# More filler products on TensorE, in three places of a fused encoder kernel

## The edit

`keep_busy` of the text stage gets an argument: how many of the layer's units must have their keys copied out of bank 5 before it may write there. Layer 0 gets eight products ahead of its first scores by key. Behind the last feed-forward product five become eleven, and two behind the transposes become four. In the tail each of the two `back_x` calls gets one filler behind each of its first three outputs, and two come ahead of `tail_d_transposed`. A text filler is 128x128 by 512 columns in float16; the tail's has the same shape.

```diff
-                def keep_busy(l, n):
-
-                    pe.wait_ge(s_ke, B * (l + 1))
+                def keep_busy(l, n, copied=B):
+
+                    pe.wait_ge(s_ke, B * l + copied)
                     for _ in range(n):
                         nc.tensor.matmul(bank[5][:], weights.qkv[:, l % 2, 0, 0:P], weights.qkv[:, l % 2, 0, 0:512], start=True, stop=True)
...
                     attn_x_transposed(g + 2)
+                    if l == 0:
+                        keep_busy(l, 8, 2)
                     scores_by_key(g, 0)
                     scores_by_key(g, 2)
...
                         keep_busy(l, 4)
                         ffn2(g + 3)
-                        keep_busy(l, 5)
+                        keep_busy(l, 11)
                         pe.wait_ge(f_g, 2 * (g + 2) + 2)
                         front.to_channels(pe, 0, bank[3], bank[4])
-                        keep_busy(l, 2)
+                        keep_busy(l, 4)
...
                                 last = nc.tensor.matmul(out, zn_i[:, s, lo:hi], d_tok[0:N_IMG, 2 + s, :], start=False, stop=True)
+                                if s + m < 2:
+                                    keep_busy(pb[3], 1)
                         last.then_inc(K["x"], 1)
...
                     back_token_logits(NPAIR - 1)
+                    keep_busy(pb[3], 2)
                     tail_d_transposed(NPAIR - 1)
                     keep_busy(pb[3], 2)
                     back_x(NPAIR - 1)
```

## The computation

```python
h = tok(x)                                     # 16x16 patches of the shifted image -> LayerNorm -> 192 channels, 36 rows
h = concat([h, txt(x_txt, mask)], axis=1)      # 4 layers on 128 text rows: 12 heads in a band of +-64, GELU feed-forward
h = h + attn(layernorm(h))                     # state-space scan over the 164 rows, 16 states for each channel
h = h + ffn(layernorm(h))                      # slots: softmax over 32 slots and over rows, 8 experts
return h

# in ffn, with Xn the rows after L2 normalisation:
logits = einsum('bmd,dnp->bmnp', Xn, sp)
D = softmax(logits, axis=1)                    # over the rows, for each slot
C = softmax(logits.reshape(b, m, n * p), axis=2).reshape(b, m, n, p)
X_tilde = einsum('bmd,bmnp->bnpd', Xn, D)      # the slot products
H = gelu(einsum('bnpd,ndh->bnph', X_tilde, W_down) + b_down)
Y = einsum('bnpd,bmnp->bmd', einsum('bnph,nhd->bnpd', H, W_up) + b_up, C)
```

## Baseline

| what | value |
|---|---|
| time, median of 3 runs | 424.22 us (423.67 to 425.73) |
| profiled execution | 424.08 us |
| its span on the slowest core, core 6 | 421.9 us (the cores: 413.8 to 421.9) |
| TensorE matmul busy | 360.6 us, 85% |
| VectorE busy | 335.7 us, 80% |
| ScalarE, GpSimd busy | 55%, 40% |
| mean granted TensorE clock, core by core | 0.961 (core 6) to 0.977 |

### Its profile

How to read it: one execution, slowest core, us unless ns; L and a number is a source line. 1 busy time by engine, 2 the same in 40 slices (tenths; PEclk the granted TensorE clock), 3 DMA queues, 4 the chain that set the end, 5 groups by cost and what they waited for, 6 DMA issues and landing times. The chain is left out here.

```text
span 421.9 us, 10631 instructions; the slowest of 8 cores (413.8 to 421.9 us)
## 1 busy us (share of the span) xinstructions
PE 360.6 (85%) x4083; PEld 263.9 (63%) x4083; DVE 335.7 (80%) x811; ACT 232.5 (55%) x506; POOL 168.5 (40%) x193
## 2 busy tenths in 40 slices
PE   3799869988879878898887998878898999699995
PEld 1487656768657667676776777755465555355463
DVE  3659753869798888988798886987999998979852
ACT  1700345958867678587585774944764532333142
POOL 3420025452166521455224454243265866365200
PEclk9999996999999999999999999996999999989976
DMA  6988346654520565304614003000000000000001
GB/s 133 138 205 205 85 122 164 152 151 120 133 25 4 150 185 112 75 4 101 148 34 122 4 2 98 2 1 0 2 1 2 1 2 0 2 1 0 2 0 49
DMA packets 17705, 28.83 MB, mean 68 GB/s; under 512 B 3208, under 2 KB 11761, under 8 KB 17656
## 3 DMA queue, kind: packets, MB, share of 16 engines
q1 hardware_dynamic: 17272, 27.65, 26.6%
q0 software_dynamic: 192, 0.39, 1.7%
q10 hardware_dynamic: 192, 0.11, 0.1%
HBM read 27.53 MB, written 0.50 MB: 66 GB/s over the span
## 5 line engine op out<-in xcount | busy, mean ns | idle before, releaser
L2251 POOL TENSOR_TENSOR y<-y,cstate 128x328 f32<-128x328 f32 x47 | 57.8, 1230 | 47.3 <-DVE cstate L2189 47.1
L959 POOL TENSOR_TENSOR shift<-key_bias,neg_max 128x384 bf16<-128x384 bf16 x64 | 55.5, 896 | 51.0 <-DVE neg_max L784 51.0
L1940 ACT ACTIVATE decay<-dt,a_neg 128x326 f32<-128x326 f32 x48 | 27.0, 565 | 48.7 <-DVE state L2181 47.6
L1603 PE MATMUL bank<-u,wC 128*128 128x328 f16 (+1 forms) x240 | 42.3, 307 | 8.8 <-DVE cstate L2189 8.3
L2181 DVE TENSOR_TENSOR_SCAN state<-decay,inp 128x328 f32<-128x328 f32 x48 | 42.4, 883 | 0.3
L1603 PE MATMUL bank<-u,wB 128*128 128x328 f16 (+1 forms) x240 | 42.2, 306 | 0.0
L1603 PEld LDWEIGHTS bank<-u,wC 128*128 128x128 f16 (+1 forms) x240 | 21.4, 98 | 26.3 <-DVE cstate L2189 17.2
L626 ACT ACTIVATE probsT<-txt_scores 128x768 f32<-128x768 f32 x32 | 25.9, 811 | 19.2 <-PE txt_scores L429 18.4
L784 DVE TENSOR_REDUCE neg_max<-txt_scores 128x6 f32<-128x768 f32 x32 | 29.2, 947 | 4.2 <-PE txt_scores L412 4.2
L1603 PEld LDWEIGHTS bank<-u,wB 128*128 128x128 f16 (+1 forms) x240 | 23.3, 99 | 12.5 <-issue 1.7
L944 POOL TENSOR_TENSOR rstd<-var_eps,half 128x1 f32<-128x1 f32 x16 | 10.5, 654 | 49.0 <-DVE var_eps L754 49.0
(11 more groups left out here) (344 smaller groups left out, 926.3 us busy)
## 6 DMA issues: line engine op xcount, KB each, us to landing
tok_w<-in_tok_w SPq DMA_DIRECT2D x5, 729.0 KB
w_qkv_raw<-in_wqkv SPq DMA_DIRECT2D x10, 240.0 KB
w_raw<-in_w SPq DMA_DIRECT2D x12, 192.0 KB
w_raw<-in_w SPq DMA_DIRECT2D x4, 576.0 KB
stage<-in_wB SPq DMA_DIRECT2D x12, 192.0 KB
stage<-in_wC SPq DMA_DIRECT2D x12, 192.0 KB
w_qkv_raw<-in_wqkv SPq DMA_DIRECT2D x4, 480.0 KB
w_raw<-in_w SPq DMA_DIRECT2D x4, 384.0 KB
```

The costliest lines, as they stand in the source:

```text
L959: nc.gpsimd.tensor_tensor(shift[:, r], key_bias[:, g % B:g % B + 1, :].to_broadcast([P, 3, S]), neg_max[:, r].unsqueeze(2).to_broadcast([P ...
L1603: last = nc.tensor.matmul(bank[:, 0:W2T], w[0:r, a, n * P:(n + 1) * P], u16[0:r, j, b, :], start=(k == 0), stop=(k == len(PASSES) - 1))
L1940: nc.scalar.activation(decay[:, n % 2, :, 1:], dt[:, j, segment(n)].rearrange("p (s t) -> p s t", s=2)[:, :, 1:], ACT.Exp, scale=a_neg[:, ...
L2251: nc.gpsimd.tensor_tensor(total, total, cstate[:, n % 2, :], ALU.add).then_inc(s_acc, 1)
```

## On the chip

About level: a run takes 0.49% more time than it did.

The kernel with the change takes 425.93 us (median) against 424.32 us before, over 42 executions of each; the ratio is 1.0049, with a 95% interval of 1.0031 to 1.0067. It is slower by about 2 us. Single executions of either kernel spread over some six microseconds; the ratio is the better number. Disturbed executions are left out of it.

What follows compares the result with a forecast made beforehand. TensorE was taken to bound the kernel where the change acts, its clock setting the price. 424.2 less 1.5 (first stretch) and 1.5 (middle), tail even, gave 421.2 us, range 416.5 to 426.0.

Steps and rivals of the forecast that it cites:

- I count the tail as even: Tail: slot products from 0.63 to 0.41 us give back 3.3 us, against 2.0 paid; net zero, some cores paying double.
- ahead of every new product: Tail: some cores already at half clock by 400 us, before any added product, so those products cost double there.
- The idea behind the products: Products nobody reads fill TensorE's idle waits to hold its clock, if idleness is what drops it; 0.25 us each at full clock.
- The first place: Half-clock stretch at 64.7 to 71.3 us, around the first probabilities: 2 us gained if held, 1.5 likeliest over eight cores.
- The middle place: Half-clock stretch at 286.4 to 293.2 us, behind the last feed-forward product: 1.5 us gained, despite an unfilled wait of 1.07 us.
- The forecast's other side: Falls stay, since waits ahead of them remain; tail pays eight products at half clock, 4.0 us: 428 us; slower 0.20.

## Afterwards

### Why the prediction was wrong

The forecast was 421.2 us with a chance of 0.54 for faster; the kernel became slower, with a ratio of 1.0049 (1.0031 to 1.0067). The measured time, 425.93 us, lies inside the stated upper end of 426.0 by 0.07 us, which speaks for nothing: it is on the wrong side of no change.

**The main cause: the tail's eight products made the tail 2.4 us longer, on every core.** From the last scan step to the end it took 27.6 us before and 30.0 with the change, and no core of the change was under 28.9. With these eight taken out again and the rest of the change kept, the tail was 27.5 us and the kernel stood at 0.9953 of before (0.9932 to 0.9974). With these eight alone it was 29.5 us and 1.0031 (1.0001 to 1.0061).

**The step that failed is the term "I count the tail as even".** It set 2.0 us for the eight products against 3.3 us that a full clock would give back. On core 4, the slowest of the profiled execution, the three fillers among the first pair's slot products put off what follows by about 0.3 us each at full clock (401.24 to 401.56, 402.02 to 402.25, 402.82 to 403.14, together 0.87), the two ahead of the transposes took 0.96 (404.08 to 405.04), and the three among the second pair's 1.48 (0.54, 0.40 and 0.54), all five of them at half clock. That is 3.3 us; 0.5 us of it falls into a wait that TensorE had there without the fillers (0.48 us for the softmax), which leaves 2.8, where this core's tail, 30.3 us, is 2.7 longer than the mean before, 27.6. Nothing was given back there, since the clock fell all the same: the windows show 0.50 from 404 to 416 us, with TensorE busy 4.00 of 4.00 us.

The core is one of six. Counted from the last scan step the clock fell on them at 11.4 to 12.4 us, where it had fallen at 10.3 to 12.0 before; the tail took 30.1 to 30.4 us, with 13.7 us at half clock against 10.2 on seven of eight cores before. On the other two it fell at 14.6 and 14.7 us, half clock lasted 10.2 us, and the tail took 29.0 and 29.1. So the eight put off the fall on some cores and were a loss on all. With the eight alone the later fall came on six cores, at 14.0 to 14.7 us, which fits the smaller loss of 1.0031. What decides between the two falls is not shown; the amount of work does not, since the same eight products lead to both.

A reading of the prediction was wrong as well: that some cores are at half clock "ahead of every new product", as they are by 400 us. The cores come to the tail up to 7.7 us apart. Counted from the last scan step, the earliest fall in the kernel before comes at 10.3 us, and the first new product starts at 9.3. With the change the first three start at 9.3 to 10.8 us and the earliest fall comes at 11.4, so three of the eight run at full clock on every core; on three cores at least five of them start ahead of the fall.

**The idea behind the products was right, but their number was wrong.** With sixteen in the same places the clock stayed at 1.00 until TensorE's last product of the tail on all eight cores, and the tail took 27.4 us, as long as with none (27.5). The expert products then took 1.16 us instead of 2.07. So the gain from a full clock and the cost of the sixteen cancel. As an estimate, sixteen times the 0.22 us between the starts of two of them, less the 0.5 us of wait, is 3.0 us for each side; the prediction's 3.3 us for the gain was near that. The kernel stood at 0.9942 (0.9909 to 0.9975), the one without any tail filler at 0.9953. Eight products paid part of that price and got at most a later fall. That doubling them would add another 2.7 us, as the cost of eight alone suggested, was shown wrong by this run.

**The first place: 1.5 us forecast, about 0.4 us found.** The time meant is that from the first unit's first probabilities to the second unit's. It was 8.0 to 9.6 us without the eight products and is 7.0 where they hold the clock, which is close to the 2 us that had been set for it. But 1.5 of 2 us asks that they hold it on three cores in four; they did on 21 of the 48 cores in the six executions that have them, against 0 of 16 without, and the mean went from 8.7 to 8.3 us. Alone these products gave a ratio of 0.9993 (0.9957 to 1.0029), which is no difference that can be told from none.

**The middle place: 1.5 us forecast, none found.** The fillers behind the last feed-forward product do close the wait of 1.46 us (0.17 is left). They end the falls behind that wait, but on 16 of 40 cores the clock falls some 7 us later, behind the wait of 1.07 us that the forecast had itself called unfilled. The time meant runs from the last feed-forward product to the first scan step. In the three executions without these fillers the clock fell behind the first wait on 13 of 24 cores: on seven for 3.4 us, and these took 20.1 us like the ten where it did not fall; on six for 6.8 us, and these took 21.1 to 21.4. On one it fell behind the later wait, and that took 22.6. With the fillers no fall came behind the first wait, and the 16 came behind the later one: three for 3.4 us took 21.2, thirteen for 6.8 us took 22.6 to 22.8, and the 24 without a fall took 20.1 to 20.2. The means are 20.5 and 21.1 us; single executions with the fillers have means from 20.4 to 21.7. At the same length an early fall costs 1.0 to 1.3 us and a late one 2.4 to 2.6: the products that the early one slows end in the later wait, while the late one slows the second pair's projections, for which the convolution ahead of the first scan step waits. That the convolution waits for them is read from the order of the program and was not tried by itself.

**The sum.** By the stage means, -0.4 in the first place, +0.6 in the middle and +2.4 in the tail make +2.6 us, against a measured 0.49% of 424.3, which is 2.1 us. One thing stays open: without the tail's products the kernel was 0.47% faster than before, where the first two stage means would make it no faster. The spans of all cores in the executions behind that ratio say where the gain lies: the mean core was 0.4 us shorter (417.15 against 417.54), the slowest 1.8 us (420.45 against 422.26). The time is that of the slowest of eight cores; why those came closer to the mean is not shown.

The forecast's other side, falls that stay where they are with all eight products at half clock for 428 us, had the right mechanism for the tail; it overpriced it, 4.0 against 2.4 to 2.8, because three of the products still ran at full clock on every core and a wait took up half a microsecond.

### What to carry to other kernels

A filler that stands on the path is a price paid for certain against a clock that may not hold: look at when the clock falls on every core, counted from a step of the program and not from the start, and count the fillers behind that point at half speed and at no gain. Half a dose can be worse than none and worse than a full one, as eight products were here beside none and sixteen, so try more than one number of them. Filling one wait can move the fall to the next, dearer place, so read what waits for the products there before filling the first.

### What the runs showed of the hardware

- The clock shows two levels, 1.00 (2.4 GHz) and 0.50 (1.2 GHz), and cores that run the same products lose it at different points of the program: counted from the end of the last scan step, the fall in the tail came 10.3 us (core 4) to 12.0 us (cores 1 and 5) later in the execution before, and 11.4 to 14.7 us later in that of the change. The Trainium skill's page "TensorE: Matmul & The Clock Gate", section "Part 1: The HAM clock gate (the "warmup" mystery)", says that the monitor runs freely and is not started by the kernel; the spread between cores agrees with it.
- In the tail the clock fell with no long wait ahead of it: the 4 us before the fall on core 0 of the kernel before have TensorE busy for 3.74 of 4.00 us, as the first row here shows, in that core's timeline with transposes and float32 slot products of 32 columns for the most part. A busy row was no sign that the clock would hold.

```profile
396.00:400.00 4.00, 3.74 (x30) 2.82 (x28) 1.92 (x5) 1.75 (x6) 0.00 (x0) 1.00 0.00 0
400.00:404.00 4.00, 3.78 (x17) 2.77 (x17) 2.95 (x18) 2.21 (x4) 0.00 (x0) 0.50 0.00 0
```

- Eight products of 512 columns in the tail left the fall where it was on 14 of 24 cores (11.4 to 12.4 us after the last scan step) and put it off to 14.0 to 14.7 us on ten, in three executions; sixteen kept the clock at 1.00 on all eight cores until TensorE's last product.
